# A decoder layer on eight cores: cross-attention scores issued for four lanes at a time

**Trace summary.** The page is one execution under the profiler, slowest core; times in us unless marked ns, Lnnn a source line. Parts: engine busy times, 40 slices in busy tenths (PEclk is TensorE's granted clock), DMA queues, the critical chain, the costliest instruction groups (busy, mean ns, idle before and its releaser), DMA issues.

```text
span 109.3 us, 2534 instructions; the slowest of 8 cores (108.5 to 109.3 us)
## 1 busy us (share of the span) xinstructions
PE 98.6 (90%) x883; PEld 75.7 (69%) x883; DVE 75.3 (69%) x255; ACT 70.0 (64%) x181; POOL 43.4 (40%) x61
## 2 busy tenths in 40 slices
PE   5999999999999698999779997989999797996891
PEld 2336757778788598999679975758678554763590
DVE  0915889865864279996774265897888497898731
ACT  5016999395868899849701137797698998991210
POOL 7150969999999999997000000000000000000000
PEclk9999999999999999999999999999999999999999
DMA  3899999999950000000000000000000000000001
GB/s 76 157 239 309 319 337 303 335 332 316 345 217 7 0 6 0 0 0 0 6 0 0 0 0 0 0 6 0 3 6 0 3 0 0 6 0 0 0 0 48
DMA packets 3180, 9.23 MB, mean 84 GB/s; under 512 B 352, under 2 KB 1632, under 8 KB 3168
## 3 DMA queue, kind: packets, MB, share of 16 engines
q1 hardware_dynamic: 3168, 9.08, 26.9%
HBM read 8.94 MB, written 0.13 MB: 83 GB/s over the span
## 4 chain that ended last, share of the span: by engine, by line
PE 65%; ACT 19%; DVE 10%; issue 3%; ACTq 0%; DVEq 0%
PE bank L346 10%; PE bank L968 8%; PE bank L973 8%; PE bank L183 8%; PE bank L464 7%; PE bank L432 6%; PE bank L375 4%; ACT ctx_kan_u L511 4%; PE bank L1017 3%; ACT ctx_kan_u L517 3%; ACT exps L335 2%; ACT probs L356 2%; PE bank L387 2%; PE bank L422 1%; ACT bank L529 1%
## 5 line engine op out<-in xcount | busy, mean ns | idle before, releaser
L749 POOL TENSOR_TENSOR spl<-spl,scaler 128x384 f32<-128x384 f32 x24 | 23.5, 1009 | 3.5 <-DMA spl<-in_spline 3.5
L346 PE MATMUL bank<-consts,exps 128*128 128x128 f32 x112 | 16.3, 278 | 1.1 <-ACT exps L335 0.8
L335 ACT ACTIVATE exps<-bank,cross_row_max 128x256 f32<-128x256 f32 x32 | 13.4, 482 | 5.1 <-DVE cross_row_max L475 5.0
L346 PEld LDWEIGHTS bank<-consts,exps 128*128 128x128 f32 x112 | 12.4, 141 | 4.6 <-ACT exps L335 3.2
L475 DVE CUSTOM_DVE_ANT_0 bank<-bank,mask_q 128x256 f32<-128x256 f32 x32 | 12.6, 455 | 3.1 <-PE bank L464 3.1
L360 DVE COPY probs<-bank 128x512 f32<-128x512 f32 x15 | 10.3, 689 | 5.8 <-PE bank L346 4.9
L335 ACT ACTIVATE exps<-bank,self_row_max 128x128 f32<-128x128 f32 (+1 forms) x32 | 11.1, 450 | 1.9 <-DVE self_row_max L442 1.9
L183 PE MATMUL bank<-idle_in 128*128 128x512 bf16 x26 | 9.0, 511 | 1.2 <-DVE idle_in L1172 1.2
L356 ACT ACTIVATE probs<-bank 128x512 f32<-128x512 f32 x13 | 7.8, 599 | 2.7 <-PE bank L346 2.6
L968 PE MATMUL bank<-x_kan_planes,spl 128*128 128x128 f32 x64 | 8.0, 278 | 1.4 <-DVE x_kan_planes L561 1.4
L464 PE MATMUL bank<-cross_k,cross_qz 32*128 32x256 f32 x64 | 9.1, 400 | 0.0
(11 more groups left out here) (137 smaller groups left out, 193.6 us busy)
## 6 DMA issues: line engine op xcount, KB each, us to landing
spl<-in_spline SPq DMA_DIRECT2D x6, 768.0 KB, 13.1
out_w<-in_out_w SPq DMA_DIRECT2D x1, 640.0 KB, 21.3
scaler<-in_scaler SPq DMA_DIRECT2D x3, 192.0 KB, 7.7
base<-in_base SPq DMA_DIRECT2D x1, 576.0 KB, 15.6
rope_c<-in_rope SPq DMA_DIRECT2D x1, 576.0 KB, 19.7
ffn_i<-in_ffn SPq DMA_DIRECT2D x1, 576.0 KB, 21.4
uniform<-in_uniform SPq DMA_DIRECT2D x1, 256.0 KB, 8.0
mask_q<-in_mask_q SPq DMA_DIRECT2D x1, 256.0 KB, 19.8
```

The source lines that it names most:

```text
L335: last = nc.scalar.activation(exps[u % len(exps)][:, g * w:(g + 1) * w], bank[:, g * w:(g + 1) * w], ACT.Exp, bias=self.row_max[t][:, h:h ...
L346: last = nc.tensor.transpose(banks[self.turn_bank[u]][:, b * P:(b + 1) * P], exps[u % len(exps)][:, b * P:(b + 1) * P], ident)
L749: nc.gpsimd.tensor_tensor(dst, kan_w(r, c), scaler[:, r], ALU.mult).then_inc(done, 1)
```

**Starting point.**

| what | value |
|---|---|
| time, median of 3 | 111.22 us |
| profiled execution | 111.13 us; span of its slowest core 109.3 us |
| spans of the cores | 108.5 to 109.3 us, granted clock 1.00 throughout |
| PE busy | 98.6 us (90%) |
| DVE busy | 75.3 us (69%) |
| ACT busy | 70.0 us (64%) |
| chain that ended last | PE 65%, ACT 19%, DVE 10%, issue 3% |
| cross attention's score matmuls, L464 | 64 instructions, mean 400 ns |
| cross attention's exponentials, L335 | 32 instructions, 64.1 to 84.7 us |

**Task.**

```python
x = x + self_attention(layernorm(x))          # causal, 16 heads of 8, 256 tokens
x = x + cross_attention(layernorm(x), ctx_1024, ctx_1024, mask)
x = x + ffn(layernorm(x))                     # silu(gate) * up, down

def cross_attention(q, k, v, mask):
    x = concatenate((q, k, v), axis=2)
    qkv = kan_linear(x, qkv_base_w, qkv_spline_w, qkv_scaler)   # silu branch + cubic B-splines
    queries, keys, values = ...               # 16 heads of 8
    scores = einsum('bhqd,bhkd->bhqk', rope(queries), rope(keys)) / sqrt(8) + mask
    attention = softmax(scores)
    context = einsum('bhqk,bhkd->bhqd', attention, values)
    return kan_linear(context, out_base_w, out_spline_w, out_scaler)
```

**Modification.** Cross attention's units are reordered so that four lanes of one pair of heads come in a row. Scores are issued for four units at once, after the transposes of the round's first two units, into five rotating banks; their bank waits reach the third exponential of the round. `probs` grows from eight buffers to twelve. The copies keep their engines and move in each engine's order; the second query tile's first values products move toward the end; the first tile's output goes through bank 5 and is divided after the last row maximum. Before the loop, four steps of the x-part value products precede the first scores and five follow, where before two, four and three stood around the two pairs.

```diff
-        probs = [sb(f"probs{n}", [P, HG * P]) for n in range(8)]
+        probs = [sb(f"probs{n}", [P, HG * P]) for n in range(12)]
...
             def pe_scores(self, pe, units):
-                for u in units:
-                    self.await_scores_free(pe, u)
                 t = self.units[units[0]][0]
                 await_(pe, self.qz_ready, t)
                 pe.wait_ge(self.k_ready, NT)
+                for u in units:
+                    self.await_scores_free(pe, u)
...
-        cross = CrossAttention("cross", [(t, 2 * pair + lane, part) for t in range(NT) for pair in range(2) for part in range(2) for lane in range(2)],
-                               [0, 5, 1, 4] * 4, [6, 7] * 8, "AD" * 8, [3, 3], [2, 2])
+        cross = CrossAttention("cross", [(t, lane, part) for t in range(NT) for part in range(2) for lane in range(HL)],
+                               [0, 5, 4, 1, 2] * 4, [6, 7] * 8, "AD" * 8, [3, 3], [5, 5])
...
-        roped_bank = [[banks[0], banks[5]], [banks[1], banks[4]]]
+        roped_bank = [[banks[0], banks[5]], [banks[7], banks[4]]]
...
                 for u in range(1, 16):
                     cross.act_exp(act, u, -1.0)
-                    if u % 2 == 0:
+                    if u == 13:
+                        cross.act_values(act, 0)
+                    if u % 4 == 2:
                         cross.act_copy(act, u - 2)
-                    if u == 11:
-                        cross.act_values(act, 0)
+                    if u % 4 == 3 and u < 15:
+                        cross.act_copy(act, u - 1)
                 cross.act_flip_out(act, 0)
+                cross.act_copy(act, 14)
                 out_kan.act_fold(act, 0, 0)
-                cross.act_copy(act, 14)
...
-                x_products(1, range(0, 2), qk=False)
+                x_products(1, range(0, 4), qk=False)
                 pe.wait_ge(ld["mask_q"], 16)
-                cross.pe_scores(pe, (0, 1))
-                x_products(1, range(2, 6), qk=False)
-                await_(pe, cross.qz_ready, 1)
-                cross.pe_scores(pe, (2, 3))
-                x_products(1, range(6, 9), qk=False)
-                for u in range(16):
+                cross.pe_scores(pe, (0, 1, 2, 3))
+                x_products(1, range(4, 9), qk=False)
+                for u in range(0, 16, 4):
                     cross.pe_turn(pe, u)
-                    if u % 2 and u + 3 < 16:
-                        cross.pe_scores(pe, (u + 3, u + 4))
-                    if u == 13:
+                    cross.pe_turn(pe, u + 1)
+                    if u < 12:
+                        cross.pe_scores(pe, range(u + 4, u + 8))
+                    if u == 12:
+                        cross.pe_turn_out(pe, 0)
+                    cross.pe_turn(pe, u + 2)
+                    if u == 12:
                         cross.pe_flip(pe, 0)
-                    if u in (5, 9, 13):
-                        n = (u - 5) // 4 * 2
-                        cross.pe_values(pe, n // HL, n % HL)
-                        cross.pe_values(pe, n // HL, n % HL + 1)
-                    if u == 11:
-                        cross.pe_turn_out(pe, 0)
+                        cross.pe_values(pe, 1, 0)
+                    cross.pe_turn(pe, u + 3)
+                    if u in (4, 8):
+                        cross.pe_values(pe, 0, u // 2 - 2)
+                        cross.pe_values(pe, 0, u // 2 - 1)
+                cross.pe_values(pe, 1, 1)
                 cross.pe_values(pe, 1, 2)
                 cross.pe_values(pe, 1, 3)
...
-                for u in range(16):
-                    if u >= 4 and u % 2 == 0:
-                        cross.dve_copy(dve, u - 3)
+                for u in range(0, 16, 4):
                     cross.dve_max(dve, u)
-                    if u == 14:
-                        cross.dve_divide(dve, 0)
-                cross.dve_copy(dve, 13)
+                    cross.dve_max(dve, u + 1)
+                    if u:
+                        cross.dve_copy(dve, u - 1)
+                    cross.dve_max(dve, u + 2)
+                    cross.dve_max(dve, u + 3)
+                    cross.dve_copy(dve, u + 1)
+                cross.dve_divide(dve, 0)
                 cross.dve_copy(dve, 15)
```

**Forecast.** PE was taken to bound the old steady rounds, a loop of latencies the new ones. Gains in the rounds and at both ends, less about 0.7 us given back, made 111.2 less 1.0: 110.2 us, range 109.3 to 111.5.

**After the run.** The edit saved 0.72% of the run time.

Over 20 executions each, the kernel before took 111.11 us and the changed one 110.34 us (109.73 to 111.28). The ratio is 0.9928, 95% interval 0.9906 to 0.9951: 0.7% faster. Now and then an execution of any kernel is slowed as a whole, with the cores of a die at a lower clock where clocks are on record (of before, one of 117.23 us here and one of 111.98 us beside the experiments), and the ratios leave such executions out. The profiled execution took 109.87 us, its slowest core spans 108.1 us where 109.3 stood before, and the eight cores 107.1 to 108.1.

The account below looks back on a forecast made before the run.

Parts of the forecast that it names:

- PE bounds the steady rounds, and four lanes take about 1.3 us where two pairs take 2.2: Cross attention's steady rounds: PE busy 5.20 of 5.20 us; four lanes at once would cut it to about 4.4 a round.
- The loop of first maximum, second, copy, third, exponential, next scores bounds a round at 5.05 us: Changed steady rounds: after PE stops being the bound, waits through DVE, ACT and PE set about 5.05 us a round.
- The rounds gain 0.15 us each, some 0.4 in all: Steady rounds of cross attention: each shortens by only 0.15 us, some 0.4 us in all.
- The second round comes about 0.6 us sooner: Start of cross attention: four maxima back to back and earlier value products bring the second round forward about 0.6 us.
- The last exponential starts near 82.7: Last round: unit 14's maximum no longer starts late, so the last exponential starts near 82.7 instead of 84.37.
- About 0.7 us of it is given back at the tail: After the last exponential: first tile's flip and one values product ahead of the last transposes cost about 0.7 us.

**Why the prediction was right, and which step missed.**

The time was forecast at 110.2 us by a saving of 1.0, and is 110.34, with 111.11 before it. The main cause is that TensorE runs the score matmuls of four 32-row lanes in the time of two: the 64 matmuls hold it for 4.6 us, where they held it for 9.1, at 0.40 us each both times. Where a tiny full-height matmul inside each group kept the two halves from overlapping, with every other order and buffer kept, a core at full clock needed 24.33 us from the first scores to the last exponential, where the changed kernel needs 20.37 and the kernel before 22.27 (the whole took 117.6 us, with most cores at a lower clock for a while). So the new order, the fifth bank and the twelve buffers are no gain by themselves; with two lanes at a time they cost about 2 us more than the old order, 0.5 of it for the added matmuls.

*PE bounds the steady rounds, and four lanes take about 1.3 us where two pairs take 2.2.* No row of the kernel before showed four lanes at once, so the 1.3 was a bet; four lanes take 1.15 us, right in kind and cautious in size. That PE bounds the old rounds was true of the second, where it was busy all of 5.19 us, and not quite of the first, 4.42 of 4.76. The Trainium skill, "TensorEngine Tiling (Array Packing)", Key Properties, says that different tiles load and multiply independently; the traces here agree, with 4.6 us for 9.1. Separate calls overlapped as well: two pairs issued one directly behind the other took 1.16 to 1.36 us and left the time as it was (110.15 and 109.98 us on the same chip).

*The loop of first maximum, second, copy, third, exponential, next scores bounds a round at 5.05 us.* Right: 5.11. With the DVE copy in that loop cut to a quarter (the rest of those probabilities left out), a round fell to 4.72 us and the kernel from 109.98 to 109.11 us, at the same PE work. The Trainium skill, "TensorEngine Tiling (Array Packing)", PSUM Bottleneck, says that after a fourfold gain on TensorE the copies out of PSUM may become the limit; here the loop holds such a copy, and the row maxima that read the scores out of PSUM.

*The rounds gain 0.15 us each, some 0.4 in all.* This step missed, in sign. I took a stretch of 5.20 us in which PE never stopped for the length of every old round. The second old round is that long (5.19), but the first took 4.76 (68.04 to 72.80), with no values products in it yet, so two old rounds are 9.95 us and two new ones 10.23: a loss of 0.28. The loop of latencies takes the same time in both new rounds, 5.11 and 5.12 us with PE busy 3.48 and 4.46, while the old schedule was shorter where PE had less to do.

*The second round comes about 0.6 us sooner.* Right, a little small. The second group's first maximum is at 68.33 in place of 69.20. The value products behind the first scores finish earlier, ACT copies the values at 65.21 in place of 66.28, and the exponential that gates the next scores comes earlier with it. That tiny full-height matmul put into the first group alone gave back 0.86 us of the start, and the kernel took 111.01 us, where the changed one took 109.98 on another chip and the old one 111.17 on both. So the start alone carries about as much as the net gain, and the last round's gain pays for the losses between and behind.

*The last exponential starts near 82.7.* Right: 82.78, from 84.37. From the last group's scores to there is 5.35 us in place of 6.38, as unit 14's scores are there with the others and no longer wait behind transposes.

*About 0.7 us of it is given back at the tail.* Too much: 0.36 us. It lies in one wait. ACT copies out the flipped first tile 1.09 us after the last exponential's start in place of 0.73, because the division now stands behind all row maxima and the flip on PE behind the transposes of unit 14. From that copy to the copy of the second tile's lanes is 3.09 us in both kernels, so the values product ahead of the last transposes cost ACT nothing.

What the prediction left out is the clock. By the slowest cores' traces the change is worth 1.2 us, by the cores at full clock 1.10, but the medians of the 20 executions gave 0.77. In a third of the executions (10 of 30) a core shows a mean granted clock of 0.984 to 0.988, and those take 110.76 us against 109.97; in the 20 of the result, the 12 without such a core lie 1.15 us below before. So the missing 0.4 us goes with these cores, though no trace of the changed kernel shows one of them, and three of its longer executions (110.61 to 111.01 us) had none. One of the variant with the first group held apart does: from the second group on its rounds are the changed kernel's, and a core whose PE was busy 2.46 of 4 us fell to half clock in the round behind and lost 1.15 us. What makes the difference stays open. Seven cores of the changed kernel had PE busy 2.37 us of the same 4 (68 to 72 us) and kept their clock. The kernel before, taken in stretches of 4 us between 60 and 84 us, had 3.23 us or more, and in 25 of 26 executions none of its cores was below 0.996; in the other one the four cores of a die were at 0.973 to 0.977. Filling PE's gaps was not tried.

The forecast landed so close because misses cancel. On the slowest cores the rounds came out 0.7 us worse than forecast, the start 0.2 better, the last group to the last exponential 0.4 better and the give-back 0.3 smaller, which makes 1.23 us of gain in place of 1.0; by the medians it is 0.77, with the clock, which wasn't in the sum, as the likely difference. That the total fell so near is luck.

**What to carry to other kernels.**

Put all lanes of 32 rows directly behind each other, with no full-height instruction between them: four lanes took 1.15 us here and two 1.13. Whether one call or two issue them mattered little. Then look for what PE's slack is worth: here most of it was at the two ends of the loop, where work queued behind PE, and the steady rounds ran into a loop of latencies through DVE, ACT and PE at once. When a stage is priced from one round, check the first and the last round too, and watch the granted clock of every core once PE starts to wait.

**What the runs showed of the hardware.**

One matmul of 128 rows and 32 columns in bf16, with 0.12 us of its own, made a group of four lanes cost 2.25 us in place of 1.08: the two lanes on either side of it no longer overlapped and took about 1.07 us each time.

TensorE's granted clock fell to half, 1.2 of 2.4 GHz, on cores where no single wait of PE in the cross attention ahead of it was longer than 1 us: PE had been busy 2.46 of 4 us on one core (first group held apart), and 2.61 of 4 us on another (every group held apart, core 4, 70 to 74 us). Yet seven cores of the changed kernel kept theirs at 2.37 of 4, and so did core 5 of the kernel with every group held apart, at 2.61 of 4. It stayed low for about 3.4 us on the first and 6.8 us on the second. Cores of one execution differ in this, with the same program: seven lost the clock in that kernel and one did not, 113.9 to 114.3 us against 112.2. The Trainium skill, "TensorE: Matmul & The Clock Gate", Part 1, says that the low clock is the default and activity releases it; the two traces agree in that the clock halved behind a round in which PE had waited (0.98 and 0.58 us on the first). Why other cores, with the same waits, were spared is open.
